# One chip, eight cores: score chunks and transposes of the two heads moved between PSUM banks, another order inside the attention unit, and half of a norm's pieces moved to an earlier stage

## What was changed

For the steps 2 to 7 head 0's scores go to banks 2 and 3 of `pS` (its fifth chunk into the first columns of bank 3), head 1's to banks 0 and 1; head 0's transposes go into the rest of bank 3, head 1's into `ring[2]`. The two heads' chunks are issued as (0, 0), (1, 1), ... and the wait on `s_far` between them is gone in these steps. Head 0's fifth chunk waits for `pt_a` (the copy of head 0's last transposes), and head 0's transposes wait for `s_min` of head 0's newest scores and for `pt_a`. `TEMPLATE` has another order: TensorE does scores, filler, transposes of head 0, value products, transposes of head 1. Eight of the 16 pieces of the ffn norm of step n+1 are woven into the projections of step n+2, the other eight stay in its attention.

```diff
--- before.py
+++ after.py
@@ -188,11 +188,12 @@
 
 
 SC_PAIRS = ((4, 1), (0, 2), (1, 3), (2, 4), (3, 0))
-S0 = (0, 896)
+SC_WHOLE = ((0, 0), (1, 1), (2, 2), (3, 3), (4, 4))
+HN_EARLY = 8
 W2_EARLY, W2_LATE = 24, 32
 LAST, SPAN = 3, 18.6
-TEMPLATE = ["sc0", "mx00", "rc1", "ex00", "mx10", "norm", "ex10", 0.15, "nm01",
-            0.6, 1.0, "nm11", "pc02", "tp02", "tp12", "pc12", "av3"]
+TEMPLATE = ["norm", "mx00", "ex00", "rc1", "mx10", "ex10", "sc0", "pc02", 0.15, "nm01",
+            0.6, "pc12", "nm11", 1.0, "tp02", "av3", "tp12"]
 TEMPLATE_A = ["ex00", "sc0", "mx00", "rc1", "ex10", "nm01", "mx10", 0.05, 0.2, 0.65, "act",
               1.0, "nm11", "pc12", "act", "av3", "tp02", "tp12", "dve", "norm", "pc02"]
 
@@ -330,8 +331,9 @@
             q = qkv_pieces(n + 2)
             cut = q.index(("qk", n + 2, DJ - 1)) + 1
             a, b = W2_EARLY, W2_EARLY + W2_LATE
-            o += w2[:11] + weave(q[:cut], w2[11:a]) + weave(q[cut:], w2[a:b])
-            o += attn_pieces(n + 2, w2[b:], hn[n + 1], w1[n + 1][:1])
+            m = weave(q[:cut], w2[11:a]) + weave(q[cut:], w2[a:b])
+            o += w2[:11] + weave(m, hn[n + 1][:HN_EARLY], 0.0, 0.8)
+            o += attn_pieces(n + 2, w2[b:], hn[n + 1][HN_EARLY:], w1[n + 1][:1])
         else:
 
             for p in w2:
@@ -375,7 +377,7 @@
             attn = attn or k == "sc"
             if k in ("a0", "a0h"):
                 self.AI.setdefault(p[1:3], len(self.AI))
-            if k in ("a0h", "v", "wo", "w1") or (k == "tp" and p[3] == 0) or (k == "w2" and p[3] == 0) \
+            if k in ("a0h", "v", "wo", "w1") or (k == "tp" and p[3] != self.beside(p[1])) or (k == "w2" and p[3] == 0) \
                     or (k == "a0" and p[1:] not in self.RB):
 
 
@@ -519,7 +521,6 @@
         self.pS = self.st.enter_context(self.nc.psum_tensor("pS", [128, 2048], F32))
         self.pO = self.st.enter_context(self.nc.psum_tensor("pO", [128, 512], F32))
         self.ring = [ps[:, 512 * k:512 * (k + 1)] for k in range(3)] + [self.sbank(0), self.sbank(1)]
-        self.pT = [ps[:, 1024:1536].bitcast(BF16), self.pS[:, 1536:2048].bitcast(BF16)]
         self.XTv = self.XT[:].rearrange("p (j b n) -> p j b n", j=DJ, b=NB)
 
 
@@ -546,9 +547,21 @@
     def sbank(self, k):
         return self.pS[:, 512 * k:512 * (k + 1)]
 
-    def score(self, hd, c):
-
-        return self.pS[:, S0[hd] + 128 * c:S0[hd] + 128 * c + 128]
+    @staticmethod
+    def beside(n):
+
+        return 1 if n < 2 else 0
+
+    def score(self, n, hd, c, w=1):
+
+        o = ((0, 896) if n < 2 else (1024, 0))[hd] + 128 * c
+        return self.pS[:, o:o + 128 * w]
+
+    def turned(self, n, hd):
+
+        if hd != self.beside(n):
+            return self.ring[2].bitcast(BF16)
+        return (self.pS[:, 1536:2048] if n < 2 else self.pS[:, 1664:2048]).bitcast(BF16)
 
     def vec(self, l, o):
         c = C_L + C_LW * l + o
@@ -580,7 +593,7 @@
 
         free = [None, None, None, None, None]
         halved = None
-        n_sc = n_zn = n_ss = n_ro = n_ln = n_ot = n_tp = n_far = 0
+        n_sc = n_zn = n_ss = n_ro = n_ln = n_ot = n_tp = n_ta = n_far = 0
         for p in self.order:
             k = p[0]
             if p in self.RB:
@@ -625,6 +638,7 @@
                         e.wait_ge(S["s_min"], 2 * n_sc)
                     if n_tp:
                         e.wait_ge(S["pt_b"], n_tp)
+                        e.wait_ge(S["pt_a"], n_ta)
                     if n_zn:
                         e.wait_ge(S["zn"], n_zn)
                         e.wait_ge(S["ss_ln"], n_ss)
@@ -739,17 +754,19 @@
                     e.wait_ge(S["s_min"], 2 * n_sc)
                 if t == 0:
                     e.wait_ge(S["roped"], 8 * n + 2 * g + 2)
-                for pair in SC_PAIRS:
+                for pair in SC_PAIRS if n < 2 else SC_WHOLE:
                     for hd, c in enumerate(pair):
                         if c >= before + own:
                             continue
-                        if (hd, c) == (1, 0) and before + own > 4:
+                        if n < 2 and (hd, c) == (1, 0) and before + own > 4:
                             e.wait_ge(S["s_far"], n_far)
+                        if n > 1 and (hd, c) == (0, 4) and n_ta:
+                            e.wait_ge(S["pt_a"], n_ta)
                         h = slice(64 * hd, 64 * hd + 64)
                         kslot, o = (1 - n % 2, 128 * (t + c)) if c < before else (n % 2, 128 * (c - before))
-                        ins = e.matmul(self.score(hd, c), self.QT[h, BT * g + 128 * t:BT * g + 128 * (t + 1)],
+                        ins = e.matmul(self.score(n, hd, c), self.QT[h, BT * g + 128 * t:BT * g + 128 * (t + 1)],
                                        self.kt(g, kslot, o, o + 128)[h, :], start=True, stop=True)
-                        if (hd, c) == (0, 4):
+                        if n < 2 and (hd, c) == (0, 4):
                             ins.then_inc(S["s_far"], 1)
                             n_far += 1
                 ins.then_inc(S["filled"], 1)
@@ -759,21 +776,26 @@
                 U = 16 * n + u
                 w = 128 * sum(self.window(n, u % 4))
                 e.wait_ge(S["p_norm"], 2 * U + hd + 1)
-                if hd:
+                if hd == self.beside(n):
                     if u == 0:
                         e.wait_ge(S["ss_ln"], 8 * n + 8)
                     if n_ln:
                         e.wait_ge(S["l_mr"], n_ln)
                     if U:
-                        e.wait_ge(S["pt_b"], U)
+                        e.wait_ge(S["pt_b" if hd else "pt_a"], U)
+                    if hd == 0:
+                        e.wait_ge(S["s_min"], 2 * n_sc - 1)
+                if hd:
                     n_tp = U + 1
+                else:
+                    n_ta = U + 1
                 for c in range(w // 128):
                     o = w * hd + 128 * c
-                    ins = e.transpose(self.pT[hd][:, 128 * c:128 * (c + 1)], self.P[U % 3][:, o:o + 128],
+                    ins = e.transpose(self.turned(n, hd)[:, 128 * c:128 * (c + 1)], self.P[U % 3][:, o:o + 128],
                                       self.EYE[:])
                 ins.then_inc(S["filled"], 1)
-                if hd == 0:
-                    free[2] = ("pt_a", U + 1)
+                if hd != self.beside(n):
+                    free[2] = ("pt_b" if hd else "pt_a", U + 1)
             elif k == "av":
                 _, n, u = p
                 g, t = u // 4, u % 4
@@ -966,7 +988,7 @@
                 w = 128 * sum(self.window(n, u % 4))
                 o = 1280 * (U % 2) + w * hd
                 e.wait_ge(S["filled"], F[("tp",) + p[1:]])
-                e.copy(self.PT[:, o:o + w], self.pT[hd][:, 0:w]).then_inc(S["pt_b" if hd else "pt_a"], 1)
+                e.copy(self.PT[:, o:o + w], self.turned(n, hd)[:, 0:w]).then_inc(S["pt_b" if hd else "pt_a"], 1)
             elif k == "ot":
                 _, n, g = p
                 e.wait_ge(S["filled"], F["av", n, 4 * g + 3])
@@ -1209,7 +1231,7 @@
                 if U:
                     e.wait_ge(S["p_exp"], 2 * U - 1 + hd)
 
-                e.tensor_tensor_reduce(self.MS[hd][:, 0:w], self.pS[:, S0[hd]:S0[hd] + w],
+                e.tensor_tensor_reduce(self.MS[hd][:, 0:w], self.score(n, hd, 0, w // 128),
                                        self.MASK[:, 640 - w:640], 1.0, 3.0e38,
                                        op0=OP.add, op1=OP.min,
                                        accum_out=self.NM[:, cc:cc + 1]).then_inc(S["s_min"], 1)
@@ -1227,7 +1249,7 @@
                 w = 128 * sum(self.window(n, u % 4))
                 o = 1280 * (U % 2) + w * hd
                 e.wait_ge(S["filled"], F[("tp",) + p[1:]])
-                e.tensor_copy(self.PT[:, o:o + w], self.pT[hd][:, 0:w]).then_inc(S["pt_b" if hd else "pt_a"], 1)
+                e.tensor_copy(self.PT[:, o:o + w], self.turned(n, hd)[:, 0:w]).then_inc(S["pt_b" if hd else "pt_a"], 1)
             elif k == "wo":
                 _, n, m = p
                 l, b = n // NB, n % NB
```

## The computation

```python
# attention-like first layer, then a two-layer block with window attention and a gated ffn
qkv = x @ W_qkv.T + b;  kv_state = cumsum(k * v, axis=1);  g = sigmoid(x @ W_gate.T + bg)
x = layernorm(x + q * kv_state * g)
for l in range(2):                                  # DEPTH
    q, k, v = split(shift_token(x) @ wqkv[l])       # 8 heads of 64
    q, k = rotary_xpos(l2norm(q) * qs, l2norm(k) * ks)
    o = local_attention(q, k, v)                    # causal, windows of 512, softmax over <= 640 keys a query tile
    x = x + o @ wo[l]
    h = layernorm(shift_token(x)) * lg + lb         # "ffn norm"
    a, g = split(h @ w1[l] + b1)                    # 2 x 2730
    x = x + (a * gelu(g)) @ w2[l] + b2
out = layernorm(x_in + x)
```

## Where the time went without the edit

| | |
|---|---|
| median of 3 runs | 1676.31 us (1675.19 to 1677.19) |
| the profiled execution | 1676.08 us, span 1674.5 us |
| TensorE (PE) busy | 1585.4 us, 95% of the span, granted clock 0.99 |
| VectorE (DVE) busy | 987.1 us, 59% |
| ScalarE (ACT) busy | 791.1 us, 47% |
| GpSimd (POOL) busy | 379.3 us, 23% |
| stretch 530 to 560 us (attention of step 2) | PE 29.21, DVE 28.11, ACT 24.79, POOL 19.71 us busy |
| stretch 500 to 530 us (end of its projections, first units) | PE 26.81, DVE 24.52, ACT 16.39, POOL 9.39 us busy |
| one VectorE instruction in the attention | `mx` 0.82 us, norm piece 0.86 (steps 0, 1) or 0.47 (steps 2, 3), `pc` 0.48, `w2` eviction 0.73 us |
| PE idle between 430 and 1440 us, longest groups | scores behind the mask's minimum (L750 <- L1212) 7.6 us in 15 times; rotary product (L718 <- L1192) 6.4 us in 6; w2 product (L838 <- issue) 5.9 us in 34 |

### Its profile

One profiled execution on the slowest core, in us unless ns is written; L12 is line 12 of the kernel. 1 busy time (PEld: TensorE's weight loads), 2 busy tenths in 40 slices (PEclk: granted clock), 3 DMA queues, 4 the chain that ended last, 5 costly groups with the idle time before them and its releaser, 6 DMA issues.

```text
span 1674.5 us, 32141 instructions; the slowest of 8 cores (1671.9 to 1674.5 us)
## 1 busy us (share of the span) xinstructions
PE 1585.4 (95%) x9723; PEld 769.7 (46%) x9900; DVE 987.1 (59%) x1937; ACT 791.1 (47%) x1459; POOL 379.3 (23%) x500
## 2 busy tenths in 40 slices
PE   6998998899999999999999999999999999999997
PEld 2443443354445544454445444544454446444443
DVE  1457786796658544863475348634775768576241
ACT  2455664674456524652454246624573457342321
POOL 3321340352004300340023003400250016001000
PEclk9999999999999999999999999999999999999998
DMA  9960000432645674797647745675466835779993
GB/s 143 167 115 26 14 27 25 80 61 52 120 86 100 120 128 76 122 156 127 118 90 131 127 79 116 111 127 97 97 110 126 179 59 97 139 149 179 170 178 93
DMA packets 40178, 180.71 MB, mean 108 GB/s; under 512 B 4176, under 2 KB 12624, under 8 KB 27344
## 3 DMA queue, kind: packets, MB, share of 16 engines
q0 software_dynamic: 28656, 157.30, 55.3%
q1 hardware_dynamic: 11360, 21.36, 3.8%
HBM read 323.34 MB, written 12.58 MB: 201 GB/s over the span
## 4 chain that ended last, share of the span: by engine, by line
PE 79%; DVE 7%; issue 6%; ACT 5%; DMA 1%; POOL 1%; DVEq 1%; ACTq 0%; POOLq 0%
PE pR L822 19%; PE pS L822 16%; PE pR L838 14%; PE pR L612 9%; PE pS L692 5%; PE pR L808 3%; PE pR L725 3%; ACT PROT L959 2%; PE pS L750 2%; PE pO L795 2%; PE pR L772 1%; PE pS L772 1%; DMA XT<-xT 1%; DVE ROT L1212 1%; PE pS L706 1%
## 5 line engine op out<-in xcount | busy, mean ns | idle before, releaser
L822 PE MATMUL pR<-HN,WA 128*128 128x512 bf16 (+1 forms) x1462 | 340.3, 379 | 1.4
L838 PE MATMUL pR<-WA 128*128 128x512 bf16 x1339 | 331.3, 379 | 10.1 <-issue 5.9
L822 PE MATMUL pS<-HN,WA 128*128 128x512 bf16 x1238 | 292.9, 379 | 1.4 <-issue 0.2
L612 PE MATMUL pR<-XT,WA 128*128 128x512 bf16 x996 | 235.1, 388 | 27.1 <-DMA XT<-xT 14.9
L1386 POOL TENSOR_SCALAR PROT<-PROT,RC 128x640 bf16<-128x640 bf16 (+4 forms) x256 | 206.8, 817 | 199.2 <-DVE RC L1222 197.3
L959 ACT ACTIVATE PROT<-ROT,NM 128x640 bf16<-128x640 f32 (+4 forms) x256 | 192.8, 754 | 112.6 <-DVE NM L1212 104.4
L822 PEld LDWEIGHTS pR<-HN,WA 128*128 128x128 bf16 (+1 forms) x1488 | 147.2, 99 | 174.1 <-issue 0.2
L1212 DVE CUSTOM_DVE_ANT_0 ROT<-pS,MASK 128x640 f32<-128x640 f32 (+4 forms) x256 | 186.1, 729 | 29.8 <-PE pS L750 18.5
L838 PEld LDWEIGHTS pR<-WA 128*128 128x128 bf16 x1408 | 127.8, 98 | 147.5 <-issue 1.1
L822 PEld LDWEIGHTS pS<-HN,WA 128*128 128x128 bf16 (+1 forms) x1264 | 123.3, 98 | 147.9
L984 ACT ACTIVATE GT<-pS,VEC 128x512 bf16<-128x512 f32 x86 | 59.1, 687 | 234.2 <-PE pS L822 226.9
(11 more groups left out here) (119 smaller groups left out, 1888.2 us busy)
## 6 DMA issues: line engine op xcount, KB each, us to landing
WA<-w_i POOLq DMA_DIRECT2D x80, 1024.0 KB, 9.6
WA<-w_i POOLq DMA_DIRECT2D x64, 704.0 KB, 8.4
WA<-wa POOLq DMA_DIRECT2D x7, 1024.0 KB, 45.6
WQKV<-wqkv_i POOLq DMA_DIRECT2D x6, 1024.0 KB, 48.6
WA<-w_i POOLq DMA_DIRECT2D x8, 768.0 KB, 8.4
outT<-SB SPq DMA_DIRECT2D x24, 256.0 KB, 6.9
TAB<-rope SPq DMA_DIRECT2D x8, 512.0 KB, 5.6
x1h<-XT SPq DMA_DIRECT2D x4, 1024.0 KB, 4.8
```

The costliest lines, as they stand in the source:

```text
L612: ins = e.matmul(bank, self.WA[:, w0 + 128 * j:w0 + 128 * (j + 1)], self.x(j, b), start=(j == 0), stop=(j == DJ - 1))
L822: ins = e.matmul(bank[0:wd, :], self.slot(i)[:, w0 + 128 * j:w0 + 128 * j + wd], self.HN[:, BT * j:BT * (j + 1)], start=(j == 0), stop=(j ...
L838: ins = e.matmul(self.ring[r], self.slot(i)[:, 128 * pc:128 * (pc + 1)], self.hg(pc), start=(pc == 0), stop=(pc == NPC - 1))
```

## A guess before measuring

The prediction took TensorE to bound the six attention stages, with VectorE keeping up. Minus 10.8, plus 8.6, plus 4, minus 2 us summed to about 0: 1675.5 us, range 1667 to 1685.

## On the chip

Change in run time: +0.61%.

The changed kernel takes 1686.16 us (median; 1685.71 to 1687.57) against 1676.75 us for the kernel before beside it: ratio 1.0061, 95% interval 1.0048 to 1.0074, slower by 9.9 us. This difference, the ratios and all medians from here on leave out the runs that were some per cent slower, with a lower granted clock on one die (without its one such run the kernel before took 1676.31 us here). It lies 1.2 us above the predicted range of 1667 to 1685 us.

A forecast was written before the change was run, and what follows sets the result against it.

The forecast's parts named there:

- TensorE sets the pace: Six attention stages, second template: TensorE runs without idle time, so only its time per unit counts while VectorE keeps up.
- The removed wait: Scores, head 1's first chunk on head 0's fifth: about 0.13 us in 80 units, minus 10.8 us.
- A second departure from the transposes: Attention units: leaving transposes for another matmul shape twice a unit costs 0.09 us in 96 units, plus 8.6 us.
- The new wait of head 0's transposes: Attention: VectorE's read of head 0's scores is late some three times a stage, about 0.25 us, plus 4 us.
- Moving half of the norm: Attention stages: gives VectorE about 0.33 us a unit; no term of its own in the sum.
- Nothing is lost in the projections: Projections: the moved half of the norm costs nothing there, as VectorE has gaps.
- The rest, such as early waits after shorter scores: Remaining effects, such as early waits after shorter scores: estimated at minus 2 us.
- The strongest way to the other side: Attention: nearly full VectorE reads head 0's scores late in most units, 0.15 us in 96, 1689 us; no separate chance.

## Review

### Why the kernel became slower, and where the prediction failed

**The main cause: what the change adds, some 22 us, is more than what it takes away, some 12 us.** It takes away a wait inside the scores (10.8 us), and moving half of the norm brings 1.3 us. It adds the new order of the attention unit, which alone, on the old banks, made the kernel 13.2 us slower (1689.3 us, ratio 1.0076), and about 9 us that came with the new banks.

**The new order.** About half of its 13.2 us, 6.5 us, is TensorE leaving its transposes for another matmul shape twice a unit: with the value products put back behind both transposes, the new order costs 6.7 us. This other half is VectorE: the norm piece now runs ahead of the pass that adds the mask and takes its minimum, and longer. TensorE's waits for that minimum grew by as much, from 7.6 us in 15 times to 14.1 us in 28. The third unit of a stage took 3.72 us instead of 2.98 with the new order, on the old banks and on the new ones, and 2.6 us once no norm piece was left in the attention. The copies of the transposes stand earlier in the new order too, and were not tested apart from the norm.

**The new banks.** The new banks alone, in the old order, cost 28.6 us (1705.0 us, ratio 1.0171). They take away a wait of 0.13 us in 80 units, 10.8 us, but tie TensorE to VectorE. The last pair of score chunks waits until head 0's transposes are copied out of the bank: with the old order 49 such waits were recorded, 23.6 us in all. Together with the new order, where the copy comes earlier, most of this is gone; it is still seen in the fourth unit of a stage, 3.17 us instead of 2.87. Moving half of the norm alone gave 1674.8 us (ratio 0.9989, interval up to 1.0000). If the parts simply added up, with the banks counted as a plain gain, 13.2 less 10.8 less 1.3 would make the kernel 1.1 us slower; it was 9.9 us. So some 9 us are left, worked out as this remainder and not measured by themselves; each of the parts is known to 2 or 3 us. They hold the waits that the banks bring and, in the slowest core, some 2 us of stops that are told below.

Point by point:

- *TensorE sets the pace, so only its time counts while VectorE keeps up.* This was the step that failed: VectorE didn't keep up, and what the new order does to its queue had no term in the sum, where the runs show 6.7 us. Even before, TensorE stood 7.6 us in 15 waits for the mask's minimum. The step held for the steady units (2.85 / 3.07 us, from 2.88 / 3.10, with six / seven ffn products), but four to eight of a stage's 15 units (first scores to first scores) are longer than before in the stages with five chunks, and they carried the loss.
- *The removed wait is worth 0.13 us a unit, 10.8 us in all.* Right in size: with the value products last, the changed kernel's steady unit was 2.74 us where the old kernel's was 2.88.
- *A second departure from the transposes costs 0.09 us in 96 units, 8.6 us.* The mechanism was right and the size of one close: a steady unit changed by 0.11 us when only the place of the value products changed. The sum was too large: 6.5 us on the old banks, 5.5 us on the new. One reason is that the first units of a stage have no transposes yet; that late units hide part of it, because TensorE would wait there anyway, is likely and not shown. The Trainium skill, TensorEngine Tiling (Array Packing), section Key Properties, states that changing the tiling mode drains TensorE; the trace agrees: five transposes ahead of five more take 0.28 us, ahead of the value products (128*64 tiles) 0.37 us.
- *The new wait of head 0's transposes, until VectorE has read head 0's scores, costs 4 us.* The idle time at this place was near that, 4.7 us in 8 waits in the slowest core, but for another reason and at another place. (The forecast's own three times a stage at 0.25 us would be 4.5 us.) The forecast took 0.86 us for a norm piece and had VectorE begin the mask pass 0.68 us after the scores; in the third unit of a stage the piece took 1.60 us, the pass began after 1.96 us, and TensorE waited 0.81 to 0.85 us in each of five stages. That unit is just as long with the new order on the old banks, so this loss is the order's and not the banks'. The other new wait, of the fifth chunk on the copy, had no term in the sum at all.
- *Moving half of the norm frees 0.33 us of VectorE a unit and costs nothing.* Right in the old order: the norm took 10.5 us a stage, then 5.25. In the changed kernel the same eight pieces take 7.5 us. The reason is where they stand. The product alone takes 0.68 us in the projections, mostly 0.86 us in the old attention order, and up to 1.60 us in the new one, beside GpSimd's normalization; GpSimd's busy time in a stage fell meanwhile, from 31.6 to 28.5 us with the new order alone. The Trainium skill, SBUF — State Buffer, section "SBUF: two separate sides", states that VectorE and GpSimd share a pair of ports as an exclusive lock: the one that starts first has it for its whole instruction, and the other fully blocks. The full block agrees with the trace. In the stages with five chunks, every product of over 0.75 us, 1200 of them in six kernels on all cores, ended 1.33 to 1.36 us after GpSimd's pass of 0.80 us had begun, wherever it started itself. The rule on the first start doesn't agree for the 1.60 us: by the profile VectorE's product began 0.25 us ahead of GpSimd's pass and still ended 1.35 us after that had begun. No run here took GpSimd's work away to prove it.
- *Nothing is lost in the projections.* Nearly right for eight pieces (0.1 us a stretch, which the banks alone show as well); with all sixteen moved, the five stretches lost 7.8 us and gave back the 7.0 us won in the attention: 1687.7 us.
- *The rest, such as early waits after shorter scores, brings 2 us.* No run shows this term. Apart from the removed wait, the only gain seen is the 1.3 us of half the norm moved.
- *The strongest way to the other side was 1689 us, by the read of head 0's scores being late in most units.* The time came within 3 us of it, the mechanism only in part: the wait for the read was recorded in 8 of 96 units in the slowest core, and more came from the order itself.

What stays open: the changed kernel's cores differ by 3.4 us in their attention stages, before by 0.8. In some cores TensorE stands still for up to 1.3 us inside or between small groups, where no semaphore of the program has it wait, and other cores of the same execution don't stop there. With the value products last, the timeline shows it in the middle of ten value products, and the queues' view of 1058 to 1060.6 us, just around it, has one packet on q8, a queue of the kind "instruction":

```profile
1059.33 0.30 PE L817 MATMUL pO<-PT,V 128*64 128x128 bf16 x4
...
1060.47 0.36 PE L817 MATMUL pO<-PT,V 128*64 128x128 bf16 x6 [0.84 <-issue]
...
q8 instruction: 1, 0.02, 2.3%
```

Stops of over 0.3 us of this kind are 12 over the eight cores of the changed kernel, 17 with the value products last and 20 with the whole norm in the projections; the new banks in the old order have 2, the kernels on the old banks 0 to 2. After each of those 49 TensorE went on 1.1 to 1.9 us after the end of a 16 KB packet of the queue q8, and such packets come about 10 us apart in the attention. So the likely cause is that TensorE's program was loaded too late; no run changed that. In the changed kernel the core without such a stop had a span of 1681.4 us, the slowest had 1.9 us of them and 1684.2 us.

### What to carry to other kernels

Sharing a PSUM bank between one engine's next write and another engine's pending read trades a fixed wait inside TensorE for a wait on the other engine's whole queue: price the new semaphores by when that queue really gets there, unit by unit, its longest run of work included. When an engine is near full (VectorE had 46.2 of 54.7 us here), work that TensorE doesn't wait for is better behind what it does wait for than ahead of it, and its length has to be read again at its new place beside the other engines. Time the parts of a combined change alone: here one gained 1.3 us, two lost 13.2 and 28.6, and all three together lost 9.9.

### What the hardware showed that was not expected

- The same bf16 VectorE product of 128x1024 took from 0.68 to 1.60 us, by its place beside GpSimd's normalization: where the two met in a stage with five chunks, it ended 1.33 to 1.36 us after GpSimd's pass had begun (0.86 us long when it started 0.47 us behind that, 0.94 us when 0.41 us behind, 1.60 us when 0.25 us ahead).
- Which engine pays depends on the order: with the old order the GpSimd work of a stage took 31.6 us and the norm 10.5, with the new one 28.5 and 14.7.
- TensorE paused 0.84 us in the middle of ten value products that have no wait between them, and went on 1.4 us after a 16 KB packet of the instruction queue q8 had ended.
